# Second attention: later stores held back, the first dilation finished first, two pairs of products added by VectorE

**Trace summary.** One profiled execution on the slowest core, in us unless ns is written; L12 is line 12 of the kernel. 1 busy time (PEld: TensorE's weight loads), 2 busy tenths in 40 slices (PEclk: granted clock), 3 DMA queues, 4 the chain that ended last, 5 costly groups with the idle time before them and its releaser, 6 DMA issues.

```text
span 821.1 us, 20064 instructions
## 1 busy us (share of the span) xinstructions
PE 750.2 (91%) x6440; PEld 621.2 (76%) x6441; DVE 406.8 (50%) x979; ACT 302.3 (37%) x876; POOL 375.5 (46%) x764
## 2 busy tenths in 40 slices
PE   8989999999989999999998714689988999999997
PEld 4678888888756999999995503344756999999994
DVE  5445564567466433433317418986276443433313
ACT  2416464455640633424250710011261533424330
POOL 8755353420133777777731220000043777777730
PEclk9779999999999999999999967899999999999999
DMA  7595664654593111111204299000793111111106
GB/s 243 175 211 147 151 145 104 167 130 91 184 342 131 53 45 53 41 56 50 56 18 155 68 240 209 5 27 26 281 345 136 53 48 54 45 52 52 45 17 231
DMA packets 54189, 96.05 MB, mean 117 GB/s; under 512 B 17711, under 2 KB 36884, under 8 KB 54136
## 3 DMA queue, kind: packets, MB, share of 16 engines
q1 hardware_dynamic: 34888, 60.02, 25.2%
q0 software_dynamic: 17520, 33.74, 14.2%
q10 hardware_dynamic: 1728, 1.57, 0.8%
HBM read 65.02 MB, written 31.52 MB: 118 GB/s over the span
## 4 chain that ended last, share of the span: by engine, by line
PE 72%; DVE 11%; DMA 7%; ACT 2%; POOL 2%; issue 2%; SPq 1%; ACTq 1%; DVEq 0%; POOLq 0%
PE ps L1539 19%; PE ps L1506 13%; PE ps L1531 7%; PE ps L789 4%; PE ps L2024 4%; PE ps L819 3%; DVE arena L1886 2%; PE ps L839 2%; PE ps L863 2%; PE ps L765 2%; DMA arena<-yd 2%; PE ps L1500 1%; DVE arena L1916 1%; PE ps L905 1%; PE ps L798 1%
## 5 line engine op out<-in xcount | busy, mean ns | idle before, releaser
L1593 ACT ACTIVATE arena<-ps,b1s 128x128 f32<-128x128 f32 x468 | 123.6, 417 | 230.2 <-PE ps L1531 230.1
L1539 PE MATMUL ps<-arena 128*128 x936 | 158.5, 328 | 1.2 <-ACT arena L1593 1.2
L1539 PEld LDWEIGHTS ps<-arena 128*128 128x128 f32 x936 | 151.4, 190 | 3.5 <-issue 1.6
L1506 PE MATMUL ps<-xnT 128*128 128x128 f32 x936 | 110.2, 275 | 1.0 <-DVE xnT L1390 0.9
L1506 PEld LDWEIGHTS ps<-xnT 128*128 128x128 f32 x936 | 108.7, 192 | 2.0 <-DVE xnT L1390 1.8
L282 POOL TENSOR_TENSOR rstd<-veps,cst 128x4 f32<-128x4 f32 (+1 forms) x12 | 14.9, 1239 | 194.4 <-DVE veps L276 194.3
L636 DVE TENSOR_REDUCE rt<-ps 98x2 f32<-98x392 f32 x96 | 53.1, 562 | 64.2 <-PE ps L819 64.1
L1620 POOL TENSOR_TENSOR credit<-credit 1x1 f32<-1x1 f32 x288 | 64.3, 223 | 37.6 <-PE ps L1501 15.6
L1640 POOL DMA_INDIRECT xnT<-xnd,gcur x72 | 71.7, 996 | 12.4 <-issue 9.2
L1402 DVE COPY xnT<-arena 128x768 f32 x78 | 44.4, 569 | 61.8 <-PE ps L1506 55.5
L1078 ACT ACTIVATE arena<-ps 98x392 f32<-98x392 f32 x96 | 46.7, 499 | 59.3 <-PE ps L839 58.9
(11 more groups left out here) (231 smaller groups left out, 1283.3 us busy)
## 6 DMA issues: line engine op xcount, KB each, us to landing
arena<-in_w SPq DMA_DIRECT2D x16, 576.0 KB, 10.0
arena<-in_w1a SPq DMA_DIRECT2D x16, 384.0 KB, 6.6
arena<-yd SPq DMA_DIRECT2D x8, 768.0 KB, 7.0
kk<-kd SPq DMA_DIRECT2D x48, 96.0 KB
qq<-qd SPq DMA_DIRECT2D x16, 264.0 KB
qq<-qd SPq DMA_DIRECT2D x16, 192.0 KB
arena<-in_w1b SPq DMA_DIRECT2D x16, 192.0 KB, 6.9
qd<-arena POOLq DMA_DIRECT2D x12, 224.0 KB, 5.9
```

Source lines behind the costliest of these rows:

```text
L1506: last = mm(hidden(r, f), wcura[r][:, f * P:(f + 1) * P], xgT[r][:, 0, :], start=f < 2, stop=False, skip_group_check=True)
L1539: last = mm(product(r), hidT[r][:, f, :], w2s[:, e, f, :], start=f == 0, stop=f == FT - 1)
L1593: last = nc.scalar.activation(hidT[r][:, f, :], hidden(r, f), ACT.Gelu, bias=b1s[l][:, bass.ds(e * FT + f, 1)])
```

**Timings so far.**

| | before |
| --- | --- |
| time, median of 3 runs | 825.62 us |
| profiled execution: its own time | 822.88 us |
| profiled execution: span of the records | 821.1 us |
| PE, DVE, ACT, POOL busy | 750.2, 406.8, 302.3, 375.5 us |
| mean granted TensorE clock | 0.961 |
| second attention's first store issued | 465.80 us |
| first product of the attention | 495.49 us |
| last sum of terms ended | 573.41 us |
| tokens transposed from | 583.55 us |

**Computes.**

```python
def _dilate_attention(q, k, v, head_dim, scale, ksz, dil):
    ...
    kp = _unfold(k, ksz, dil).reshape(B, nh, head_dim, kk, L)
    vp = _unfold(v, ksz, dil).reshape(B, nh, head_dim, kk, L)
    attn = jnp.einsum('bncl,bnckl->bnlk', qr, kp) * scale
    attn = jax.nn.softmax(attn, axis=-1)
    out = jnp.einsum('bnlk,bnckl->bnlc', attn, vp)
...
for g in range(G):
    qkv = jnp.einsum('oi,bihw->bohw', qkv_w, xg[g]).reshape(nd, 3, B, gd // 3, H, W)
    for i in range(nd):
        outs.append(_dilate_attention(qkv[i, 0], qkv[i, 1], qkv[i, 2], hd, scale, KSZ, DILATIONS[i]))
y = jnp.stack(outs).reshape(B, H, W, C)
return y @ proj_w.T + proj_b
```

**Change tried.** The GpSimd stores wait until the seven stores of phase 0 have landed. SyncE reads the first dilation's keys and values first, then queries and keys of the two others, then their values; ScalarE issues only the first queries. VectorE and TensorE finish the first dilation (scores, softmax, values, sums) before the products of the second. In the last dilation two pairs of products (4 and 5, 7 and 8) are added by VectorE in front of TensorE, so it sums seven terms and not nine; the result is copied out in two halves, by ScalarE and VectorE. The term and result buffers lie elsewhere in the arena, which changes what they wait for.

```diff
--- before.py
+++ after.py
@@ -1729,14 +1729,18 @@
         stage_rest = [ar(b * PERB + GRP * PIX, [GRP // 2 * PIX], ROWS1) for b in range(SPU)]
         QKV_BANKS = ((4, 5), (6, 7), (0, 1), (2, 3))
         prod = ar(SPU * PERB, [NN, CHQ, PIX])
-        term = [ar(k * HD * QPIX, [HD, QPIX]) for k in range(TERMS)]
-        acc = [ar((TERMS + 1 + i) * HD * QPIX, [QPIX * HD]) for i in range(3)]
+        term = [ar(SPU * PERB - (k + 1) * HD * QPIX, [HD, QPIX]) for k in range(TERMS)]
+        acc = [ar(i * HD * QPIX, [QPIX * HD]) for i in range(3)]
+        partner = ar(3 * HD * QPIX, [HD, QPIX])
         yl = xt_(0, [TILES, C])
         sc = [rt[:, i * NN * QPIX:(i + 1) * NN * QPIX] for i in range(3)]
         mx1 = rt[:, 3 * NN * QPIX:3 * NN * QPIX + QPIX]
         sm1 = [rt[:, 3 * NN * QPIX + (1 + i) * QPIX:3 * NN * QPIX + (2 + i) * QPIX] for i in range(3)]
         yT = [rt[0:KC + 1, u * 2 * BT:(u + 1) * 2 * BT].rearrange("p (k n) -> p k n", k=2) for u in range(2)]
 
+        ONE_BY_ONE = [(n, None) for n in range(NN)]
+        SUMMED = (ONE_BY_ONE, ONE_BY_ONE, [(0, None), (1, None), (2, None), (3, None), (4, 5), (6, None), (7, 8)])
+        TERMS_TO = [len(SUMMED[0]), len(SUMMED[0]) + len(SUMMED[1]), sum(len(terms) for terms in SUMMED)]
         SCORES, SUMS = ((6, 7), (0, 1), (4, 5)), (2, 6, 0)
 
         def image_half(step):
@@ -1816,6 +1820,11 @@
             nc.vector.memset(rows_[:, 6:9, :, SIDE - d:SIDE], 0.0).then_inc(s_("columns_clear"), 1)
             v.wait_ge(s_("columns_clear"), 1)
 
+        def summed(i, half):
+
+            return (acc[i].rearrange("p (x c) -> p c x", c=HD)[:, half * HD // 2:(half + 1) * HD // 2],
+                    ps[:, SUMS[position(i)] + half, :].rearrange("p (c x) -> p c x", x=QPIX))
+
         def attn1_sync(sp):
 
             for b in (7, 6):
@@ -1825,15 +1834,18 @@
             store_main(sp, 5, 0)
             wait_stored(sp, 0)
             load_qk(sp, 2, 1)
-            wait_stored(sp, 1)
-            load_qk(sp, 1, 1)
-            wait_stored(sp, 2)
-            load_qk(sp, 0, 1)
             sp.wait_ge(s_("edges_clear"), len(edges))
-            for i in LAST_FIRST:
+            load_v(sp, 2)
+            for i in (1, 0):
+                wait_stored(sp, position(i))
+                load_qk(sp, i, 0)
+                load_qk(sp, i, 1)
+            for i in (1, 0):
                 load_v(sp, i)
             for i in LAST_FIRST:
                 sp.wait_ge(s_("acc_ready"), position(i) + 1)
+                if i == 0:
+                    sp.wait_ge(s_("acc_upper"), 1)
                 for quarter in range(4):
                     dst = y1d.rearrange("(g i b) (q n) c -> i q b g (n c)", i=3, b=SPU, q=4)[i, quarter]
                     sp.dma_start(dst, acc[i][quarter * 32:(quarter + 1) * 32]).then_inc(s_("y1_out"), 16)
@@ -1846,6 +1858,7 @@
         def attn1_pool(pool):
             for b in range(BLKS):
                 ln_power(pool, 2, range(b, b + 1))
+            wait_stored(pool, 0)
             store_main(pool, 4, 1)
             for b in (5, 4):
                 store_rest(pool, b, 1)
@@ -1916,7 +1929,7 @@
                 return vec.tensor_tensor(in_columns(to, i, n), shifted(v1, i, n),
                                          weight.unsqueeze(1).broadcast_to([P, HD, QR, w]), ALU.mult)
 
-            made = [0]
+            made, pairs = [0], [0]
 
             def next_term():
 
@@ -1929,33 +1942,49 @@
             def values(i):
                 v.wait_ge(s_(f"v_in{i}"), 4 * 16)
                 if position(i) == 0:
-                    for phase in range(3):
+                    for phase in range(2):
                         wait_stored(v, phase)
-                for n in range(NN):
-                    value_product(i, n, next_term()).then_inc(s_("pv_term"), 1)
+                if position(i) == 2:
+                    wait_stored(v, 2)
+                for n, second in SUMMED[position(i)]:
+                    to = next_term()
+                    if second is None:
+                        value_product(i, n, to).then_inc(s_("pv_term"), 1)
+                        continue
+                    if pairs[0]:
+                        v.wait_ge(s_("pv_term"), made[0] - 1)
+                    value_product(i, n, to)
+                    value_product(i, second, partner).then_inc(s_("pair"), 1)
+                    pairs[0] += 1
+                    v.wait_ge(s_("pair"), pairs[0])
+                    vec.tensor_tensor(in_columns(to, i, n), in_columns(to, i, n), in_columns(partner, i, n), ALU.add)\
+                        .then_inc(s_("pv_term"), 1)
 
             for step in range(QKV_STEPS):
                 v.wait_ge(s_("qkv_mm"), step + 1)
                 to, of = staged(step, 1)
                 vec.tensor_copy(to, of).then_inc(s_("qkv_vec"), 1)
-            for i in (2, 1):
-                for col in range(3):
-                    products(i, col)
+            for col in range(3):
+                products(2, col)
             scores(2)
-            products(0, 0)
             weights(2)
             values(2)
+            for col in range(3):
+                products(1, col)
+            products(0, 0)
+            scores(1)
             products(0, 1)
+            weights(1)
             products(0, 2)
-            scores(1)
-            weights(1)
             values(1)
             scores(0)
             weights(0)
             values(0)
-            v.wait_ge(s_("pv_term"), NN * len(DIL))
+            v.wait_ge(s_("pv_term"), TERMS_TO[2])
             for u in range(2):
                 vec.memset(rt[KC:KC + 1, u * 2 * BT:u * 2 * BT + BT], 1.0).then_inc(s_("y_ones"), 1)
+            v.wait_ge(s_("pv_sum"), TERMS_TO[2])
+            vec.tensor_copy(*summed(0, 1)).then_inc(s_("acc_upper"), 1)
 
             for b in range(BLKS):
                 v.wait_ge(s_("proj1_mm"), b + 1)
@@ -2012,7 +2041,7 @@
 
             def neighbour_sums(i):
                 pos = position(i)
-                for n in range(NN):
+                for n, _ in SUMMED[pos]:
                     m = made[0]
                     made[0] += 1
                     pe.wait_ge(s_("pv_term"), m + 1)
@@ -2021,12 +2050,12 @@
                         cs = slice(half * HD // 2, (half + 1) * HD // 2)
                         src = term[m % TERMS][:, cs].rearrange("p c (y x) -> p (c y) x", x=SIDE)[:, :, x0:x0 + w]
                         dst = ps[:, SUMS[pos] + half, :].rearrange("p (r x) -> p r x", x=SIDE)[:, :, x0:x0 + w]
-                        last = mm(dst, ident, src, start=n == 0, stop=n == NN - 1, skip_group_check=True)
+                        last = mm(dst, ident, src, start=n == 0, stop=(n, _) == SUMMED[pos][-1], skip_group_check=True)
                     last.then_inc(s_("pv_sum"), 1)
 
             channel_sums(2)
+            neighbour_sums(2)
             channel_sums(1)
-            neighbour_sums(2)
             channel_sums(0)
             neighbour_sums(1)
             neighbour_sums(0)
@@ -2046,6 +2075,7 @@
                 if b < 2:
                     pe.wait_ge(s_("y_ones"), b + 1)
                     pe.wait_ge(s_("acc_ready"), 3)
+                    pe.wait_ge(s_("acc_upper"), 1)
                 if b >= 2:
                     pe.wait_ge(s_("proj1_out"), b - 1)
                 for j in range(TPB):
@@ -2084,9 +2114,8 @@
                 act.wait_ge(s_("qkv_mm"), step + 1)
                 to, of = staged(step, 0)
                 nc.scalar.activation(to, of, ACT.Copy).then_inc(s_("qkv_act"), 1)
-            for i in LAST_FIRST:
-                wait_stored(act, position(i))
-                load_qk(act, i, 0)
+            wait_stored(act, 0)
+            load_qk(act, 2, 0)
 
             def copy_scores(i):
                 pos = position(i)
@@ -2101,7 +2130,10 @@
 
             def value_sums(i):
                 pos = position(i)
-                act.wait_ge(s_("pv_sum"), NN * (pos + 1))
+                act.wait_ge(s_("pv_sum"), TERMS_TO[pos])
+                if pos == 2:
+                    nc.scalar.activation(*summed(i, 0), ACT.Copy).then_inc(s_("acc_ready"), 1)
+                    return
                 u = SUMS[pos]
                 nc.scalar.activation(acc[i].rearrange("p (x c) -> p c x", c=HD),
                                      ps[:, u:u + 2, :].rearrange("p u (c x) -> p (u c) x", x=QPIX), ACT.Copy)\
@@ -2109,8 +2141,9 @@
 
             copy_scores(2)
             exponentials(2)
+            wait_stored(act, 2)
+            value_sums(2)
             copy_scores(1)
-            value_sums(2)
             exponentials(1)
             copy_scores(0)
             exponentials(0)
```

**Forecast.** Bound taken as DMA first, then a chain mostly on VectorE with TensorE at its end. Earlier start 7, order -1.2, pairs 2.5, copy 0.2: 8.5 us; 825.6 - 8.5 = 817.1 us, range 811.5 to 823.

**Effect.** Run time went down by 1.0%.

| | before | after |
| --- | --- | --- |
| time, median of 14 runs each | 825.58 us (818.10 to 831.26) | 816.07 us (811.56 to 820.91) |
| ratio of the times | | 0.9895, 95% interval 0.9868 to 0.9922 |
| profiled execution: span of the records | 821.1 us | 815.5 us |
| PE, DVE busy | 750.2, 406.8 us | 752.2, 410.0 us |
| mean granted TensorE clock | 0.961 | 0.958 |

The kernel became faster by 1.05%, 8.7 us (6.4 to 10.9) by the ratio. The ratios compare executions of a kernel with those of the kernel before from the same session and leave out those in which the core ran in its slower state, while a median in us is over all executions of the kernel, so the two need not agree to the last us.

What follows compares the result with a forecast made beforehand.

Steps and rivals of the forecast that it cites:

- GpSimd's stores no longer run ahead of the first reads: Start of the stage: with GpSimd's stores held back, VectorE starts some 7 us earlier (1 to 11 possible).
- the earlier landing of the first phase's stores: Last store before the first reads: takes 4.0 us and not 8.18, so the reads start about 4 us earlier.
- from the issue of the reads to the first product: First reads to VectorE's first product: 13 us instead of 15.8, with some 3.1 MB of held-back stores beside them.
- The order of work: VectorE, first product to last softmax: same work in another order, 1.2 us lost.
- The wait of the first dilation for its own scores: VectorE in the first dilation: idles about 2.7 us while the first scores are summed and exponentiated.
- the wait saved later: VectorE after the first dilation: loses fewer waits, 1.5 us saved against 2.7 us of new idle time.
- the case for a slower kernel: Whole kernel: starved first reads plus gaps of the new order give 829 us; chance of slower 0.06.
- The pairs: Last dilation: seven terms for TensorE and two adds on VectorE instead of nine terms, 2.5 us gained.
- My 13.9 us: Last dilation, first product to TensorE's last term: VectorE's 12.3 us plus 1.6 us, against 16.4 before.
- The split copy: After the last sum: the 1.89 us copy is halved beside 10.46 us of filler matmuls, 0.2 us counted.
- Its first half: Slower case, first reads: 3.1 MB of stores lie beside them and starve them, VectorE starts 3 us later.
- Its second half: Slower case, new order: gaps, with TensorE's clock falling in them, cost 3 us more than the saved terms give.

**Why the prediction was right.**

I forecast 817.1 us, and 816.07 us was measured: 1.05% faster, the ratio's interval 0.9868 to 0.9922. That the total came out within 1.1 us is partly luck: one gain was put 3.6 us too low, the others together about 3.2 us too high.

**The main cause: GpSimd's stores no longer run ahead of the first reads.** I forecast that VectorE's first product would come about 7 us earlier in the stage; it came 10.6 us earlier, 19.10 us after the first store instead of 29.69. With the wait of GpSimd's stores removed and everything else of the change kept, the first product came at 31.08 us again and the kernel took 824.64 us, the time of the kernel before (ratio 0.9999, 0.9966 to 1.0031). That the hold brings the first product forward was right. Of the two halves of this gain, the earlier landing of the first phase's stores was forecast at 4 us and measured 3.75 (3.6 to 5.2 over all kernels with the hold). The other, from the issue of the reads to the first product, was forecast to shrink from 15.8 to 13 us and shrank to 9.0; this is the term that was mis-sized. I had let all 3.1 MB of the held-back stores run beside the reads. In the trace only 1.20 MB of them moved between the issue of the reads and the first product, and GpSimd takes 8.9 us to issue all seventeen. But that is not what changed: before, it was 1.42 MB in that stretch, and the rest of the 3.15 MB had moved ahead of it. What changed is above all how soon the reads leave. The last of the four query reads was issued 1.4 us after the first and not 6.6, and landed 7.6 us after that and not 9.22, so 5.2 of the 6.8 us come from the issue. With the hold removed again it was 6.0 and 10.46 us. Taken together this points to the stores under way when the reads are issued, and not to those issued behind them; no run varied the two apart from each other.

The Trainium skill, DMA: Bandwidth & Descriptors, section "Issuing engines are not separate DMA queues", says that DMAs from SyncE, ScalarE and GpSimd run on the same 16 DMA engines and interleave. The trace agrees in so far as reads on ScalarE's queue were slowed by GpSimd's stores: they took 8.5 us at the median with those issued ahead of them and 4.8 us with those issued behind.

**The order of work: right in direction, mis-sized.** I forecast that from the first product to the last softmax the new order would cost 1.2 us, 2.7 us of new idle time less 1.5 us of waits saved; in the profile it cost 3.6 (65.21 us and not 61.56). VectorE's waits account for 3.5 of them (6.81 us and not 3.31). The wait of the first dilation for its own scores, put at 2.7 us, measured 1.99 + 0.75 = 2.74, and the wait saved later was 1.87 us, for the second dilation's scores. What I left out are new waits: 1.31 us for the first dilation's values, which are read behind its keys beside the held-back stores, 0.81 us more than before for term buffers (1.50 us and not 0.69), and 0.5 us in two shorter waits for TensorE. TensorE summed those terms at a granted clock of 0.50. Before the change it was 0.54 and VectorE waited too, so the lower clock is not new with the change, but it costs more there; I had named it only in the case for a slower kernel, and not in the sum. The 3.6 us are also the upper end: four other kernels whose code is the same up to the last weights took 62.7 to 64.9 us over this stretch, 1.2 to 3.3 us more than before the change.

That the new order costs a little does not make it dispensable. With the stores held back alone, in the old order, the first product came 8.8 us early but the kernel took 822.18 us: VectorE then waited 4.71 us for the second dilation's queries, which need the held-back stores. With the reads reordered too, it waited 14.39 us and the kernel was no faster than before (ratio 0.9999, 0.9948 to 1.0051). The order of work is what carries the early start to the end.

**The pairs: right, and a little over-sized.** I forecast 2.5 us from seven terms in place of nine; the stretch from the last weights to the first filler behind the last sum went from 16.20 to 14.27 us, 1.9 us. My 13.9 us, counted to the end of the last sum, was short by 0.5: VectorE's eleven operations took 12.5 us and not 12.3, and the last sum ended 1.9 us behind them and not 1.6. With nine terms put back into the changed kernel it was 17.29 us, and the kernel took 819.52 us, 3.4 us more, though the intervals just overlap: in the new order TensorE comes into the last dilation behind VectorE. With matmuls put into TensorE's idle gaps, after which its clock stayed at 1.00, nine terms took 16.19 us. So the pairs are worth 1.9 us by themselves and also cover 1.1 us of backlog: at the lower clock TensorE started the second dilation's sums 2.86 us behind VectorE's first product and not 1.58.

**The split copy: nothing.** I counted 0.2 us. The copies took 1.03 us in place of 1.89, but twelve filler matmuls stand between the last sum and the tokens' transposes, and from the first filler to the first transpose it was 10.30 us before, after, and with the single copy put back. With ten fillers it was 9.42 us with two copies and 10.10 us with one: the gain is real and hidden.

The parts add up: 10.6 - 3.6 + 1.9 + 0 = 8.9 us in the stage, against 8.7 us (6.4 to 10.9) in the ratio of the times. The new place of the term and result buffers has no part of its own in this sum: no run changed it alone, and what it is worth is not shown.

The case I gave for a slower kernel did not come about. Its first half, reads starved by the stores that are held back onto them, did not happen: the stores that ran beside the reads were 1.20 MB, no more than the 1.42 MB of before. Its second half came in part: the new order with its gaps and the lower clock cost 3.6 us where the saved terms gave 1.9, so 1.7 us more and not 3.

**What to carry to other kernels.**

When the first consumer needs only part of what is being stored, hold back the other stores until that part has landed and its reads are issued, and then check that the next consumer's data does not become the new wait; here the hold was worth 3.8 us of stage in the old order of work, and 10.6 us with the rest of the change in place (119.45 us without it, 108.88 with it). A saving in front of fixed filler work is worth nothing until the filler is cut too, and then only until the data behind it ends last: two fillers less gave 0.88 us of their 1.71. Where VectorE adds terms for TensorE, compare both engines' rows from the moment the weights are ready: the gain depends on whether TensorE arrives there with a backlog.

**What was not expected.**

The reads of the first dilation varied more than anything else: with the stores held back, 8.9 to 12.3 us from their issue to the first product, in kernels that issue the same first reads. In the 12 us cases (12.12, 12.16, 12.28 us) the reads left as fast as in the 9 us ones (8.86 to 9.96), but the last of the queries landed only 10.4 to 10.6 us after its issue, and not 7.5 to 8.2. Why was not tried; all three had issued their reads at 8.73 to 8.77 us after the first store, but two other kernels with 8.65 and 8.73 us had 9.96 and 9.27.

Executions of one kernel spread by over 1% on one core, and the granted clock moves with the time: among the 14 runs of the changed kernel, the one of 811.56 us had a mean clock of 0.964, the one of 820.91 us 0.954. The sixteen runs of the three kernels with matmuls in TensorE's gaps had 0.960 to 0.975, the fourteen of the changed kernel 0.952 to 0.966. TensorE is busy for about 750 us, so by an estimate from these figures 0.01 of clock is worth some 8 us, about as much as the whole gain; that is why the parts here were read inside one stage and not from the medians.
